# The fade of Mamba's carried state, and scale and shift of the stream's update, on GpSimd instead of VectorE

## The chip, the cores and the metric

One core of a Trainium2 chip runs the whole program. The metric is the device time of one execution in microseconds; the kernel before was run three times. The trace is from one profiled execution, taken by the hardware profiler on that core.

## The reference

The program is one block of a network on a stream of 4 batches by 1024 tokens by 256 features: half of a mixture of experts, a Mamba layer with its own layer norms, and half of the same mixture again. Cut to what matters here:

```python
x = x + 0.5 * _L0_ffn_ref(_layernorm(x, axis=-1), L0_ffn_router_w, L0_ffn_w1, L0_ffn_w2)
x = x + _L0_attn_ref(_layernorm(x, axis=-1), ...)      # the Mamba layer
x = x + 0.5 * _L0_ffn_ref(_layernorm(x, axis=-1), L0_ffn_router_w, L0_ffn_w1, L0_ffn_w2)

def _mamba_block(x, ...):
    mu = jnp.mean(x, axis=-1, keepdims=True)
    var = jnp.mean((x - mu) ** 2, axis=-1, keepdims=True)
    xn = (x - mu) * jax.lax.rsqrt(var + EPS) * ln_w + ln_b
    u = xn @ W_in                                      # z, xBC (convolved, silu), dt (softplus)
    ...
    def step(h, inp):
        x_t, B_t, C_t, dt_t = inp
        dA = jnp.exp(dt_t * A)
        h = h * dA[..., None, None] + jnp.einsum('bh,bhp,bn->bhpn', dt_t, x_t, B_t)
        y = jnp.einsum('bhpn,bn->bhp', h, C_t)
        return (h, y)
    ...
    g = y * jax.nn.silu(z)
    g = g * jax.lax.rsqrt(jnp.mean(g * g, axis=-1, keepdims=True) + EPS) * rms_w
    return x + g @ W_out
```

Since the Mamba layer gets the normed stream and adds its own input back, the stream becomes `x + (x - m) * r` plus the layer's output, that is `x * (1 + r) - m * r`: a scale `1 + r` and a shift `-m * r` for each token.

## The kernel before

The Mamba layer is done in 32 chunks of 128 partitions by 256 features; a chunk is 32 tokens of each of the 4 batches. The recurrence is computed chunk by chunk: inside a chunk by matmuls with decay factors, and from chunk to chunk by the carried state `Hs` (128 partitions by 256 elements).

Each engine has its own function (`mamba_dve` for VectorE, `mamba_pool` for GpSimd, `mamba_act` for ScalarE, `mamba_pe` for TensorE, `mamba_sync` for loads) with the same loop over `i`, and in a turn each issues, in an order written out by hand, pieces of chunks `i - 1` to `i + 4`. Engines run their own list in order and meet by semaphores: `wait_ge(S(name), n)` waits for a count, `then_inc` raises it; `after` is such a wait that is left out for a count of 0. `hold` raises a semaphore of its own just ahead of an instruction of the same engine. DMAs that GpSimd issues stand in its list as instructions.

The lines that matter:

- L1081 `weighted` multiplies the stepped input by a decay, both in SBUF. L1075 `carried` multiplies the carried part of the output, in PSUM, by a decay. L1089 `faded` multiplies the carried state by the chunk's decay `ee`. These three are the start of VectorE's turn.
- L997 to L1001 `stats`: mean and variance of the stream two chunks ahead, in the little tile `ma` (columns 6 and 7 mean and variance, 8 and 9 the two bases of a power). L1150 `deviation`, on GpSimd, raises them to -1/2, into columns 10 and 11. L1006 `norm` makes the doubly normed rows for the matmuls; L1007 and L1008 make scale and shift in columns 12 and 13; L1284 `shifted`, on ScalarE, updates the stream with them.
- L1096 `decays` (four a chunk), L1103 `gate`, L1035 `conv` (15 instructions), L1068, L1041 `silu`, L1047 to L1063 are the rest of VectorE's turn.
- On TensorE: L1451 `inter` reads the carried state, L1473 `state` makes the chunk's own part of the new state once L1075 has emptied the PSUM bank, L1502 transposes the normed rows, L1538 `intra` multiplies inside the chunk.
- On ScalarE: L1290 `normed`, L1358 `finish`, L1297 `out_of_heads` and L1305, the tanh of the convolution, stand in that order.
- On GpSimd: L1170, L1175, L1181, L1186, L1165 issue DMAs that add to SBUF: the carried part to the output, the chunk's own part to the state, the part turned around to the output, an expert's choice to the stream, the layer's output to the stream. L1155 and L1160 make the factor of the gate's root mean square, which L1358 reads.

## Time and profile before

| what | value |
|---|---|
| median of 3 runs | 1253.42 us (1251.99 to 1257.73) |
| the profiled execution | 1250.24 us |
| its span, first to last instruction | 1248.4 us |
| TensorE busy, matmuls | 975.2 us (78%) |
| VectorE busy | 917.3 us (73%) |
| ScalarE busy | 740.8 us (59%) |
| GpSimd busy | 553.4 us (44%) |

Busy times are summed over the whole span, which has three stages with different limits; the Mamba layer takes the part from about 380 to 880 us, and the rows below are from one turn of its loop. In a timeline a row gives the start, the length, the engine, the line, the operation, output and inputs by name, the shapes and, in brackets, the idle time of that engine ahead of the row and what ended it. A row with `x15` merges instructions of one line that stand in a row. A row may start before the end of the row ahead, as the engines overlap the tail of one instruction with the start of the next.

### The profile page before, as it was taken

What the parts mean: (1) busy time and instruction counts of PE and PEld (TensorE: products, weight loads), DVE (VectorE), ACT (ScalarE), POOL (GpSimd) and SP (SyncE); (2) the same over time, 40 slices, a digit from 0 to 9 for tenths busy, and PEclk for the clock granted to TensorE, in tenths of its full rate; (3) what the DMA queues carried; (4) which work ended last, traced back from release to release, by engine and by line L of the source; (5) the groups of instructions that cost most, each with busy time, mean ns of one, the idle gap of its engine ahead of it and who ended that gap; (6) DMA issues with size and microseconds to landing.
All of it is one profiled execution on the core that took longest, in us unless ns stands there. A gap on an engine that the chain in (4) does not pass through costs nothing.

```text
span 1248.4 us, 41818 instructions
## 1 busy us (share of the span) xinstructions
PE 975.2 (78%) x14928; PEld 823.4 (66%) x14928; DVE 917.3 (73%) x2840; ACT 740.8 (59%) x1751; POOL 553.4 (44%) x611
## 2 busy tenths in 40 slices
PE   1218887999928999999988999999533888799981
PEld 1217775999926777777776777777423777699871
DVE  7767555555628999999988999998865755455765
ACT  4435443566627888888877888877432444356540
POOL 4743555333332444444445445443374455533331
PEclk9999898999968999999999999999755988999996
DMA  9784444544334566656656566664324534646876
GB/s 273 246 207 93 103 104 125 108 100 102 85 101 89 113 122 120 118 108 118 122 105 125 112 114 120 120 110 87 65 90 109 102 100 107 137 96 109 189 165 223
DMA packets 205963, 154.25 MB, mean 124 GB/s; under 512 B 122753, under 2 KB 172929, under 8 KB 205633
## 3 DMA queue, kind: packets, MB, share of 16 engines
q0 software_dynamic: 41952, 72.86, 28.0%
q1 hardware_dynamic: 155744, 71.33, 25.1%
q10 hardware_dynamic: 8064, 7.38, 2.1%
q8 instruction: 125, 2.05, 0.7%
q14 instruction: 78, 0.63, 0.2%
HBM read 41.37 MB, written 56.10 MB: 78 GB/s over the span
## 4 chain that ended last, share of the span: by engine, by line
PE 37%; DVE 27%; issue 16%; DMA 7%; POOL 5%; ACT 4%; SPq 3%; another core or an unknown queue 1%; DVEq 0%; POOLq 0%; ACTq 0%
PE bank L769 17%; PE bank L782 15%; DVE lake L1035 7%; DVE arena L1096 4%; DMA lake<-turned_y 2%; DVE q_ L1015 2%; POOL disp L656 2%; DVE lake L1041 2%; ACT lake L1305 1%; DVE lake L1075 1%; PE bank L1425 1%; SPq L702 1%; DVE lake L1063 1%; ACT lake L511 1%; PE bank L567 1%
## 5 line engine op out<-in xcount | busy, mean ns | idle before, releaser
L769 PE MATMUL bank<-arena,weights 128*128 128x128 f16 x3744 | 254.5, 225 | 81.7 <-DMA arena<-disp 48.4
L769 PEld LDWEIGHTS bank<-arena,weights 128*128 x3744 | 232.9, 101 | 95.5 <-issue 92.1
L720 POOL DMA_INDIRECT ychosen<-arena,didx x156 | 157.4, 1009 | 293.1 <-ACT arena L829 146.2
L872 DVE TENSOR_TENSOR arena<-arena 128x512 f32<-128x512 f32 x156 | 107.9, 692 | 191.0 <-ACT arena L818 155.7
L782 PE MATMUL bank<-weights,arena 128*128 x1872 | 241.1, 280 | 3.9 <-issue 3.8
L818 ACT ACTIVATE arena<-bank 128x512 f32<-128x512 f32 x156 | 93.2, 598 | 254.1 <-PE bank L769 131.5
L782 PEld LDWEIGHTS bank<-weights,arena 128*128 128x128 f16 x1872 | 181.6, 101 | 28.1 <-issue 5.6
L656 POOL DMA_INDIRECT disp<-lake,sloti x128 | 132.9, 1039 | 47.6 <-issue 37.8
L1035 DVE SCALAR_TENSOR_TENSOR lake<-lake,vec 128x128 f32<-128x128 f32 x480 | 128.7, 345 | 0.0
L877 DVE TENSOR_TENSOR arena<-arena 128x512 f16<-128x512 f32 x156 | 107.9, 692 | 5.4
L1181 POOL DMA_DIRECT2D lake<-turned_y x32 | 27.8, 870 | 188.8 <-DMA turned_y<-lake 188.8
L822 ACT ACTIVATE arena<-arena 128x512 f16<-128x512 f32 x156 | 98.4, 631 | 5.0
L1096 DVE TENSOR_TENSOR arena<-arena,cb 128x512 f32<-128x512 f32 x128 | 84.7, 684 | 0.2 <-ACT arena L1264 0.2
L1465 PEld LDWEIGHTS bank<-a,arena 128*128 128x128 f16 x2048 | 64.2, 98 | 24.8 <-issue 21.7
L1186 POOL DMA_DIRECT2D X<-yg x64 | 64.6, 1010 | 34.0 <-DMA X<-yg 24.2
L829 ACT ACTIVATE arena<-bank 128x256 f32<-128x256 f32 x156 | 59.1, 379 | 30.8 <-PE bank L782 23.1
L1264 ACT ACTIVATE arena<-bank 128x512 f32<-128x512 f32 x128 | 70.9, 596 | 9.1 <-PE bank L1465 7.8
L1494 PE MATMUL bank<-wo,arena 128*128 128x256 f32 x256 | 65.6, 400 | 10.1 <-ACT arena L1274 10.1
L1465 PE MATMUL bank<-a,arena 128*128 128x64 f16 x2048 | 73.1, 193 | 0.2
L1425 PE MATMUL bank<-xnT,wx 128*128 128x128 f32 x512 | 65.7, 284 | 0.0
L1425 PEld LDWEIGHTS bank<-xnT,wx 128*128 128x128 f32 x512 | 63.1, 201 | 0.0
L1425 PE MATMUL bank<-wz,xnT 128*128 128x512 f32 x128 | 62.8, 613 | 0.0
(176 smaller groups left out, 1897.2 us busy)
## 6 DMA issues: line engine op xcount, KB each, us to landing
arena<-in_w SPq DMA_DIRECT2D x16, 512.0 KB, 8.0
yg<-ychosen SPq DMA_DIRECT2D x32, 256.0 KB, 2.9
X<-yg POOLq DMA_DIRECT2D x64, 128.0 KB, 3.6
arena<-lake SPq DMA_DIRECT2D x128, 64.0 KB, 3.4
lake<-lake POOLq DMA_DIRECT2D x32, 256.0 KB, 4.2
turned_y<-lake SPq DMA_DIRECT2D x128, 64.0 KB, 1.8
lake<-turned_y POOLq DMA_DIRECT2D x32, 256.0 KB, 4.1
lake<-ychosen SPq DMA_DIRECT2D x32, 256.0 KB, 3.8
```

The lines of the kernel that those rows point to most:

```text
L656: pool.indirect_dma_start(disp[g // HG], bass.IndirectOffsetOnAxis(ap=sloti[g % HG][:, i:i + 1], axis=0), drow[g % HG][:, j * ROW:(j + 1) ...
L720: pool.indirect_dma_start(ychosen, bass.IndirectOffsetOnAxis(ap=didx[:, t % NIDX:t % NIDX + 1], axis=0), ysb[n % YB][:, :], None).then_inc ...
L769: mm = pe.matmul(o, chunk(where, 2 * ("hl".index(w) * WN + c * HID + m * P), P), v, start=c == 0 and n_ == 0, stop=c == KD - 1 and n_ == 2)
L782: mm = pe.matmul(down_ps(n), x, chunk(where, 2 * ((2 + "hl".index(w)) * WN + c * D), D), start=c == 0 and n_ == 0, stop=c == KH - 1 and n_ ...
L818: act.activation(hr[n % 2][:, :], up_ps(n)[:, :], ACT.Relu, scale=1.0 / WSCALE).then_inc(S("hr"), 1)
L822: act.activation(hh[n % HB][:, :], hr[n % 2][:, :], ACT.Square).then_inc(S("hh"), 1)
L872: dve.tensor_tensor(hq[n % 2][:, :], hr[n % 2][:, :], hr[n % 2][:, :], ALU.mult).then_inc(S("hq"), 1)
L877: dve.tensor_tensor(hl[n % HB][:, :], hq[n % 2][:, :], hh[n % HB][:, :], ALU.subtract).then_inc(S("hl"), 1)
L1035: dve.scalar_tensor_tensor(out=o, in0=taps(p, c, QT)[:, j], scalar=vc(V_CW, j * DC + c, 1), in1=o, op0=ALU.mult, op1=ALU.add).then_inc(S(" ...
L1096: dve.tensor_tensor(u, u, cb[k % 2][:, g * TG:(g + 1) * TG].unsqueeze(1).to_broadcast([P, NH, TG]), ALU.mult)\
L1425: m = pe.matmul(o, x if tokens_first else ww, ww if tokens_first else x, start=c == 0, stop=last and c == KD - 1)
L1465: m = pe.matmul(o, upto[:, t * P:(t + 1) * P], a16[p][:, n * NH:(n + 1) * NH], start=n == 0, stop=n == 1)
```

## The change

GpSimd gets `faded` at the head of its turn, ahead of `add_carried`, and `shift` behind `add_state`; VectorE loses `faded` and the last two instructions of `norm`. The aggregate of the statistics now waits for the shift of the chunk before; the power waits for the norm and the update of the chunk before; the update waits for the norm too. The lines move with it: the rows of the changed kernel have its own line numbers, up to 10 off those before (there L1155 is the fade, L1176 adds the carried part, L1141 is the power, L1146 and L1147 make scale and shift).

```diff
--- before.py
+++ after.py
@@ -996,6 +996,7 @@
                 dve.wait_ge(S("m_xsum"), 32 * (k + 1))
                 chain.link(dve.bn_stats(ma[:, 0:6], Xk(k)))
                 hold(dve, "dve")
+                after(dve, "m_shift", 2 * k)
                 chain.link(dve.bn_aggr(ma[:, 6:8], ma[:, 0:6]))
                 dve.tensor_scalar(ma[:, 8:9], ma[:, 7:8], EPS, None, ALU.add)
                 dve.tensor_scalar(ma[:, 9:10], ma[:, 7:8], 1.0 + EPS, EPS * EPS, ALU.mult, ALU.add).then_inc(S("m_va"), 1)
@@ -1004,9 +1005,6 @@
                 dve.wait_ge(S("m_ra"), k + 1)
                 after(dve, "m_xm", k)
                 dve.tensor_scalar(xn[:, :], Xk(k), ma[:, 6:7], ma[:, 11:12], ALU.subtract, ALU.mult).then_inc(S("m_xn"), 1)
-                dve.tensor_scalar(ma[:, 12:13], ma[:, 10:11], 1.0, None, ALU.add).then_inc(S("m_shift"), 1)
-                dve.scalar_tensor_tensor(out=ma[:, 13:14], in0=ma[:, 6:7], scalar=-1.0, in1=ma[:, 10:11],
-                                         op0=ALU.mult, op1=ALU.mult).then_inc(S("m_shift"), 1)
 
             def steps(k):
                 p = k % 2
@@ -1081,14 +1079,6 @@
                 dve.tensor_tensor(by_head(dtxw[:, :]), by_head(dtx[k % 2][:, :]), heads(ee[:, NH:2 * NH], HP), ALU.mult)\
                     .then_inc(S("m_dtxw"), 1)
 
-            def faded(k):
-                dve.wait_ge(S("m_inter"), k + 1)
-                dve.wait_ge(S("m_ee"), k + 1)
-                after(dve, "m_state", 16 * k)
-                by_half = Hs[:, :].rearrange("p (h e) -> p h e", e=HP)
-                dve.tensor_tensor(by_half, by_half, ee[:, 2 * NH:].unsqueeze(2).to_broadcast([P, NH // 2, HP]), ALU.mult)\
-                    .then_inc(S("m_Hd"), 1)
-
             def decays(k, g):
                 dve.wait_ge(S("m_L"), 4 * k + g + 1)
                 dve.wait_ge(S("m_cb"), k + 1)
@@ -1106,7 +1096,6 @@
                 if inside(i):
                     weighted(i)
                     carried(i)
-                    faded(i)
                 if inside(i + 2):
                     stats(i + 2)
                 if inside(i):
@@ -1147,7 +1136,24 @@
             def deviation(k):
                 pool.wait_ge(S("m_va"), k + 1)
                 hold(pool, "pool")
+                after(pool, "m_xn", k)
+                after(pool, "m_xm", k)
                 pool.tensor_tensor(ma[:, 10:12], ma[:, 8:10], mhalf[:, 0:2], ALU.pow).then_inc(S("m_ra"), 1)
+
+            def shift(k):
+                pool.wait_ge(S("m_ra"), k + 1)
+                hold(pool, "pool")
+                pool.tensor_scalar(ma[:, 12:13], ma[:, 10:11], 1.0, None, ALU.add).then_inc(S("m_shift"), 1)
+                pool.tensor_scalar(ma[:, 13:14], ma[:, 6:7], ma[:, 10:11], -1.0, ALU.mult, ALU.mult).then_inc(S("m_shift"), 1)
+
+            def faded(k):
+                pool.wait_ge(S("m_inter"), k + 1)
+                pool.wait_ge(S("m_ee"), k + 1)
+                after(pool, "m_state", 16 * k)
+                by_half = Hs[:, :].rearrange("p (h e) -> p h e", e=HP)
+                hold(pool, "pool")
+                pool.tensor_tensor(by_half, by_half, ee[:, 2 * NH:].unsqueeze(2).to_broadcast([P, NH // 2, HP]), ALU.mult)\
+                    .then_inc(S("m_Hd"), 1)
 
             def rms(k):
                 pool.wait_ge(S("m_ss"), k + 1)
@@ -1187,6 +1193,7 @@
 
             for i in range(FIRST, LAST):
                 if inside(i):
+                    faded(i)
                     add_carried(i)
                 if inside(i + 3):
                     add_choice(i + 3, 0)
@@ -1194,6 +1201,8 @@
                     deviation(i + 2)
                 if inside(i):
                     add_state(i)
+                if inside(i + 2):
+                    shift(i + 2)
                 if inside(i - 1):
                     rms(i - 1)
                 if inside(i + 3):
@@ -1281,6 +1290,7 @@
 
             def shifted(k):
                 act.wait_ge(S("m_shift"), 2 * (k + 1))
+                act.wait_ge(S("m_xn"), k + 1)
                 act.activation(Xk(k), Xk(k), ACT.Identity, scale=ma[:, 12:13], bias=ma[:, 13:14]).then_inc(S("m_xm"), 1)
 
             def normed(k):
```

VectorE at the start of a turn, before: `lake<-bank,ee` is `carried`, `Hs<-Hs,ee` the fade, `ma` the little tile of the statistics, `xn` the norm's output; in brackets the semaphores that a row waits for.

```order
L1075 TENSOR_TENSOR lake<-bank,ee 128x512 [waits m_ee,m_inter,m_car]
L1089 TENSOR_TENSOR Hs<-Hs,ee 128x256 [waits m_state,m_ee,m_inter]
L997 BN_STATS ma<-X 128x6 [waits m_xsum]
L999 BN_AGGR ma<-ma 128x2 [waits chain]
L1000 TENSOR_SCALAR ma<-ma 128x1 [waits chain]
L1001 TENSOR_SCALAR ma<-ma 128x1
L1096 TENSOR_TENSOR arena<-arena,cb 128x64x8 [waits m_cb,m_L]
L1103 TENSOR_TENSOR lake<-lake 128x512 [waits m_gz,m_sum]
L1096 TENSOR_TENSOR arena<-arena,cb 128x64x8 [waits m_cb,m_L]
L1006 TENSOR_SCALAR xn<-X,ma 128x256 [waits m_xm,m_ra]
L1007 TENSOR_SCALAR ma<-ma 128x1
L1008 SCALAR_TENSOR_TENSOR ma<-ma 128x1
```

VectorE at the same place now:

```order
L1073 TENSOR_TENSOR lake<-bank,ee 128x512 [waits m_ee,m_inter,m_car]
L997 BN_STATS ma<-X 128x6 [waits m_xsum]
L1000 BN_AGGR ma<-ma 128x2 [waits chain,m_shift]
L1001 TENSOR_SCALAR ma<-ma 128x1 [waits chain]
L1002 TENSOR_SCALAR ma<-ma 128x1
L1086 TENSOR_TENSOR arena<-arena,cb 128x64x8 [waits m_cb,m_L]
L1093 TENSOR_TENSOR lake<-lake 128x512 [waits m_gz,m_sum]
L1086 TENSOR_TENSOR arena<-arena,cb 128x64x8 [waits m_cb,m_L]
L1007 TENSOR_SCALAR xn<-X,ma 128x256 [waits m_xm,m_ra]
L1086 TENSOR_TENSOR arena<-arena,cb 128x64x8 [waits m_cb,m_L] x2
```

The fade is gone from behind `carried` and the two instructions on one element from behind the norm; the aggregate has a wait for `m_shift`.

GpSimd over one turn, before: `X<-arena` or `X<-xo` adds the layer's output, `lake<-lake` the carried part, `X<-yg` an expert's choice, `Hs<-hn` the state, `lake<-turned_y` the turned part.

```order
L1165 DMA X<-arena 128x256 [waits m_xm,m_x]
L1170 DMA lake<-lake 128x512 [waits m_yi,m_yd]
L1186 DMA X<-yg 128x256 [waits m_xsum,m_yg]
L1150 TENSOR_TENSOR ma<-ma,mhalf 128x2 [waits m_va]
L1175 DMA Hs<-hn 128x256 [waits m_Hd,m_hn]
L1155 TENSOR_SCALAR mss<-mss 128x1 [waits m_ss]
L1160 TENSOR_TENSOR mss<-mss,mhalf 128x1 [waits m_ms,m_x]
L1186 DMA X<-yg 128x256 [waits m_xsum,m_yg]
L1181 DMA lake<-turned_y 128x512 [waits m_car,m_yw]
```

GpSimd over the same turn now:

```order
L1171 DMA X<-arena 128x256 [waits m_xm,m_x]
L1155 TENSOR_TENSOR Hs<-Hs,ee 128x256 [waits m_state,m_inter,m_ee]
L1176 DMA lake<-lake 128x512 [waits m_yi,m_yd]
L1192 DMA X<-yg 128x256 [waits m_xsum,m_yg]
L1141 TENSOR_TENSOR ma<-ma,mhalf 128x2 [waits m_va,m_xm,m_xn]
L1181 DMA Hs<-hn 128x256 [waits m_Hd,m_hn]
L1146 TENSOR_SCALAR ma<-ma 128x1 [waits m_ra]
L1147 TENSOR_SCALAR ma<-ma 128x1
L1161 TENSOR_SCALAR mss<-mss 128x1 [waits m_ss]
L1166 TENSOR_TENSOR mss<-mss,mhalf 128x1 [waits m_ms,m_x]
L1192 DMA X<-yg 128x256 [waits m_xsum,m_yg]
L1187 DMA lake<-turned_y 128x512 [waits m_car,m_yw]
```

The fade stands ahead of the adding of the carried part, behind the adding of the layer's output of the chunk before (the first row); the two instructions on one element stand between the addition to the state and the mean square.

## Rows read from the trace of the kernel before

**Rows 1.** Busy time by stretch, one turn; microseconds and (instructions) of each engine:
```profile
601.71:617.46 15.75, 14.70 (x271) 11.56 (x270) 14.88 (x47) 13.33 (x38) 7.59 (x9) 1.00 0.64 119
```

**Rows 2.** Timeline of VectorE; start, length, engine, line, operation, output<-inputs:
```profile
605.85 0.68 DVE L1063 TENSOR_TENSOR lake<-bank,dt 128x512 f32<-128x512 f32 x1
606.63 0.69 DVE L1081 TENSOR_TENSOR lake<-lake,ee 128x512 f32<-128x512 f32 x1
607.24 0.68 DVE L1075 TENSOR_TENSOR lake<-bank,ee 128x512 f32<-128x512 f32 x1
607.84 0.41 DVE L1089 TENSOR_TENSOR Hs<-Hs,ee 128x256 f32<-128x256 f32 x1
...
610.29 0.69 DVE L1096 TENSOR_TENSOR arena<-arena,cb 128x512 f32<-128x512 f32 x1
610.96 0.41 DVE L1006 TENSOR_SCALAR xn<-X,ma 128x256 f32<-128x256 f32 x1
611.29 0.15 DVE L1007 TENSOR_SCALAR ma<-ma 128x1 f32<-128x1 f32 x1
611.36 0.15 DVE L1008 SCALAR_TENSOR_TENSOR ma<-ma 128x1 f32<-128x1 f32 x1
611.42 1.29 DVE L1096 TENSOR_TENSOR arena<-arena,cb 128x512 f32<-128x512 f32 x2
612.62 4.03 DVE L1035 SCALAR_TENSOR_TENSOR lake<-lake,vec 128x128 f32<-128x128 f32 x15
...
617.46 0.83 DVE L1041 SCALAR_TENSOR_TENSOR lake<-lake 128x640 f32<-128x640 f32 x1 [0.21 <-ACT lake L1305]
```

**Rows 3.** Timeline of TensorE, the same turn:
```profile
605.38 0.70 PE L1451 MATMUL bank<-Hs,cm 64*128 64x256 f32 x4
...
607.98 0.65 PE L1473 MATMUL bank<-lake,bt 128*64 128x256 f32 x4 [0.76 <-DVE lake L1075]
...
614.42 0.38 PE L1502 MATMUL bank<-cst,xn 128*128 128x128 f32 x2
```

**Rows 4.** Timeline of ScalarE, the same turn:
```profile
613.10 0.61 ACT L1284 ACTIVATE X<-X,ma 128x256 f32<-128x256 f32 x1
614.85 0.81 ACT L1290 ACTIVATE xnT<-bank,vec 128x128 f32<-128x128 f32 x2 [1.14 <-PE bank L1502]
...
615.70 0.47 ACT L1358 ACTIVATE xo<-bank,mss 128x256 f32<-128x256 f32 x1
616.13 0.60 ACT L1297 ACTIVATE lake<-bank 128x512 f32<-128x512 f32 x1
616.68 0.74 ACT L1305 ACTIVATE lake<-lake 128x640 f32<-128x640 f32 x1
```

**Rows 5.** Timeline of GpSimd, the same turn:
```profile
605.02 1.19 POOL L1165 DMA_DIRECT2D X<-arena  x1
608.47 0.86 POOL L1170 DMA_DIRECT2D lake<-lake  x1 [2.25 <-DVE lake L1075]
...
609.57 1.36 POOL L1150 TENSOR_TENSOR ma<-ma,mhalf 128x2 f32<-128x2 f32 x1
610.31 1.48 POOL L1175 DMA_DIRECT2D Hs<-hn  x1
611.33 1.43 POOL L1155 TENSOR_SCALAR mss<-mss 128x1 f32<-128x1 f32 x1
612.97 0.69 POOL L1160 TENSOR_TENSOR mss<-mss,mhalf 128x1 f32<-128x1 f32 x1 [0.21 <-POOL mss L1155]
```

**Rows 6.** Timelines of VectorE and ScalarE, end of the next turn:
```profile
628.32 4.03 DVE L1035 SCALAR_TENSOR_TENSOR lake<-lake,vec 128x128 f32<-128x128 f32 x15
...
632.65 0.60 ACT L1297 ACTIVATE lake<-bank 128x512 f32<-128x512 f32 x1 [0.78 <-PE bank L1538]
633.15 0.73 ACT L1305 ACTIVATE lake<-lake 128x640 f32<-128x640 f32 x1
```

**Rows 7.** Source view of one decay line; ns min/median/max of one:
```profile
L1096 DVE TENSOR_TENSOR arena<-arena,cb x128: 680/684/695, 387.3 to 884.5; 128x512 f32<-128x512 f32 x128
```

## The prediction

> **What bounds the kernel now.** I read the busy times by stretch first, then the timelines of VectorE, TensorE, ScalarE and GpSimd over one turn of the Mamba loop, then the groups by line for the durations' spread. The turn from one L1041 to the next lasts 15.75 us and VectorE is busy for 14.88 of it, ScalarE for 13.33, TensorE for 14.70, GpSimd for 7.59 [rows 1]. By the shares VectorE is the bound, and work taken off it should pay in full. The timelines say something else: two paths run side by side from one VectorE instruction, L1075 (607.24 to 607.92), and end almost together.
>
> The one path stays on VectorE. After L1075 come the fade L1089, the statistics, the decays, the norm L1006, the two little instructions L1007 and L1008, two more decays and the 15 taps of the convolution, which end at 612.62 + 4.03 = 616.65 [rows 2]. The other leaves VectorE: TensorE idles 0.76 us for L1075, starts L1473 at 607.98 and reaches the transposes L1502 at 614.42 to 614.80; ScalarE has waited 1.14 us for those, runs L1290, L1358 and L1297 in a row, and is through L1297 at 616.13 + 0.60 = 616.73 [rows 3, 4]. Both meet in ScalarE's tanh L1305, which needs the last tap and a free ScalarE. It starts at 616.68, that is 0.03 after the last tap; and the next VectorE instruction, L1041, waits for it, the one idle time of VectorE in the turn (0.21 us) [rows 2, 4].
>
> How early could L1305 have started for ScalarE? One turn later the taps end at 628.32 + 4.03 = 632.35 and L1305 starts at 633.15, with L1297 ending at 633.25: there ScalarE was the last, and L1305 began 0.10 before L1297's record ended [rows 6]. In the turn above this gives 616.73 - 0.10 = 616.63 against 616.68. So the path over TensorE and ScalarE is only 0.05 us shorter than VectorE's. From L1041 to L1075 the loop has VectorE alone, without a gap, and the last three of that stretch are L1063, L1081, L1075 [rows 2].
>
> There is a third path. The norm L1006 starts at 610.96, 0.03 after GpSimd's power L1150 ends (609.57 + 1.36 = 610.93) [rows 2, 5]. VectorE could have been there at about 610.89, since a row starts some 0.08 before the end of the row ahead where nothing waits (L1075 at 607.24, L1081's end at 607.32) and L1096 ends at 610.97 [rows 2]. GpSimd's power does not wait for the statistics: it stands behind the add of the carried part (L1170) and the add of an expert's choice, and L1170 waits for L1075 and starts 0.55 after its end, at 608.47 [rows 5]. Norm, then, hangs on L1075 through GpSimd's queue.
>
> **The change part by part.** *The fade leaves VectorE.* L1075 to L1089 is 0.60 us and L1089 at 607.84 to the next row's start is, by the same overlap, 0.41 - 0.08 = 0.33 us. Times 32 chunks this is 10.6 us of VectorE's time. None of it reaches the end: it only brings the statistics and decays forward by 0.33, and norm still waits for L1150, which stays where it is as long as L1170 does. The idle time moves ahead of L1006 and grows from 0.07 to some 0.40.
>
> *Scale and shift leave VectorE.* L1007 and L1008 start at 611.29 and 611.36 and the decays after them at 611.42, so they cost 0.13 us a turn [rows 2]. This lies behind norm and does shorten VectorE's path, from 616.65 to 616.52, but L1305 finds ScalarE free only at 616.63: 0.05 us is left, and 31 x 0.05 = 1.6 us over the loop; in turns where the taps come later, up to 0.13 each, at most 4 us. In turns like that of rows 6 it gains nothing. I take 1.4 us.
>
> *Scale and shift on GpSimd.* They stand behind the addition to the state, which ends at 610.31 + 1.48 = 611.79 [rows 5]. The nearest row, L1155, an instruction on one element, is through 0.97 after that (611.33 + 1.43 = 612.76). Between 0.3 each (the state's add is out of the way for the second) and 0.97 each they end between 612.4 and 613.7. The cost is none within those ends: ScalarE's L1284, now at 613.10, then starts by 613.75 and ends by 614.4, and L1290 can start only at 614.85 [rows 4]. Behind them in GpSimd's queue wait L1155 and L1160 of the gate's mean square, the second half of the choice, the turned part and the stream's output. L1160 ends now at 612.97 + 0.69 = 613.66 and would end by 615.6; its reader L1358 starts at 615.70. Hidden, with 0.1 us of cover at the worst end; the cost without cover would be the overrun, once a turn. The new waits (of the aggregate for the shift of the chunk before, of the power for norm and update of the chunk before) were met long before: L1284 of this turn ends at 613.7, and the next power would start a turn after 609.57, at 625.3. They cost nothing. Behind the aggregate only VectorE's own next rows are queued.
>
> *The fade on GpSimd.* It now stands ahead of L1170 and waits for L1451 (605.38 + 0.70 = 606.08 by TensorE's row) and for the stream's output L1165 ahead of it in the queue (605.02 + 1.19 = 606.21) [rows 3, 5], so it starts at about 606.3. Its length no row shows. GpSimd's power on one element, L1160, takes 0.69 us [rows 5]; for 255 elements more VectorE's own rate is a lower end, L1075 less L1089, 0.68 - 0.41 = 0.27 us; if its two inputs are read one after another, 0.54. That is 0.96 to 1.23 us, an end at 607.3 to 607.5, a whole microsecond before L1170 starts. Queue and power are not moved, and the state's addition finds the fade done.
>
> What is left is what runs beside it. L1081 starts at 606.63, in the middle of the fade, and both read two tensors from SBUF; L1063 and L1075, before and after, read one of theirs from PSUM (bank) [rows 2]. L1081 is on the part of the loop that has VectorE alone, so a delay of it is paid by L1075, by both paths, in every turn. The nearest row for such company is L1096 at 610.29, which runs beside the power L1150: its 128 runs lie between 680 and 695 ns [rows 7], so the presence of a GpSimd instruction that reads two elements costs under 0.02 us. It says nothing of 256 elements. The lower end of the price is 0 (I exclude a gain: nothing that L1081 waits for is moved). The upper end, where L1081 cannot begin before the fade is over, is 606.3 + 0.96 - 606.63 = 0.63 us. I choose in between: the fixed part of the fade does no harm, as L1096 shows, and the streams exclude each other, so L1081 loses the fade's streaming time, 0.27 to 0.54, middle 0.40. It is my judgment and not a row: no GpSimd instruction in this trace reads a tile of this size beside VectorE. Over 31 turns this is 12.4 us.
>
> The Trainium skill, page "SBUF — State Buffer", section "Who interferes with whom", says that a VectorE instruction with two SBUF inputs contends with a GpSimd instruction that reads SBUF, and that the one which comes second is blocked until the first is done. By that rule the price here would be the upper end, 0.63 us a turn; the runs of L1096 beside the power do not show a block of a whole instruction.
>
> **Sum.** 1250.24 (the profiled execution) - 1.4 + 12.4 = 1261.2 us, 11.0 more than before. The median of the three runs, 1253.42, lies 3.2 above the profiled execution; on it the forecast is 1264 us. With 0.27 and 0.54 for the stall it is 1260 and 1269.
>
> **The rivals.** *No conflict*: L1081 and the fade share nothing that matters, or VectorE goes first and the fade ends 0.6 us later, still ahead of L1170. For it: L1096's narrow spread. Against it: 2 elements there, 256 here. Only the 1.4 us are left: 1252 on the median, no change.
>
> *The whole fade goes first*: L1081 waits for the end of it, 0.63 x 31 = 19.5 us, less 1.4: 1271 to 1272. For it: the fade starts 0.3 us ahead of L1081. Against it: L1096. The Trainium skill, page "GPSIMD Engine Reference", section "3.1 Elementwise — side-by-side cycle accounting", has 4497 ns for an addition of 2048 elements; 256 of them would be an estimated 0.56 us, the fade 1.25 us and this rival 28 us.
>
> *GpSimd becomes the bound*: if the fade lasts more than 608.47 - 606.3 = 2.17 us, three times L1160, the adds, the power and norm all come later by the rest. At 2.6 us that is 0.43 a turn, 13 us, 1265. Also where L1165 runs late a shorter fade is enough, but in few turns.
>
> *VectorE is the bound after all* (the other side): the place is L1305. If TensorE's and ScalarE's path ends with VectorE only because VectorE paces it, it closes up too, and 0.33 + 0.13 = 0.46 us a turn, 14.7 us over 32, are saved: 1239. It decides once L1297 ends before 616.5 and the power before 610.6. For it: VectorE's 14.88 of 15.75. Against it: the turn of rows 6, and that nothing between L1473 and L1297 was seen waiting for VectorE.
>
> **How the numbers follow.** Streams exclude each other 0.42, whole fade first 0.14, GpSimd the bound 0.05: slower, 0.61. No conflict 0.30: within 0.5% (6 us, about what a measurement of this kernel can tell from no change). VectorE the bound 0.09: faster. The range reaches from 1250, which keeps most of "no conflict", to 1276, past "whole fade first" with 0.63; outside stay the 0.09, a few hundredths of "no conflict", and the estimate of 28 us. The likeliest case by itself has 1260 to 1269.
>
> **What would show it.** Right: L1081 (or its successor by name) longer than its 0.69 us, or starting later after the row ahead, by 0.27 to 0.54; the fade on GpSimd starting 0.2 to 0.4 before it; the idle time ahead of norm, put down to the power, grown to some 0.4 us; L1305 starting 0.10 before L1297's end; the turn at 16.1 us. Wrong: L1081 at 0.69 us in its place (then the time is that of "no conflict"), L1170 later than 0.55 after L1075, L1284 or L1358 waiting for GpSimd, or a turn under 15.6 us.

## The result, and the profile after

The changed kernel takes 1262.34 us, the median of 12 runs (1260.07 to 1267.89); the kernel before takes 1251.63 (12 runs, 1247.67 to 1258.55). The ratio is 1.0082, with a 95% interval from 1.006 to 1.0103: about 10 us slower. The profiled execution lasts 1260.59 us, its span 1258.7, against 1250.24 for the profiled execution of before. The ratios, here and below, are not plain quotients of two medians and differ from those by up to 0.2%. Three slow runs are left out of them: 1269.24 and 1275.88 us of v2_early_square, and 1791.59 us of x2_fade_tanh at a granted clock of 0.754.

Most lines have moved in the source. The weighted product, L1081, is L1079 now; the carried product L1075 is L1073; the norm L1006 is L1007; the decays L1096 are L1086, the gate L1103 is L1093, the taps L1035 are L1033, and the first instruction of a turn, L1041, is L1039. On GpSimd the fade is new as L1155, the add of the carried part L1170 is L1176, the first half of the choice L1186 is L1192, the power L1150 is L1141, and scale and shift are L1146 and L1147. ScalarE's tanh L1305 is L1315.

VectorE lost three instructions a turn. To see what it has of that, look at one turn as busy time by stretch, in the columns of [rows 1]:

```profile
605.03:621.39 16.36, 14.77 (x270) 11.56 (x270) 14.91 (x43) 13.23 (x38) 8.73 (x12) 1.00 0.60 115
```

The turn is 16.36 us, where the one in [rows 1] is 15.75. VectorE runs 43 instructions in place of 46 (the 47 of [rows 1] take in the first of the next turn) and is busy for 14.91 us in place of 14.88: fewer instructions, and no less busy time. One of those left has become longer. The same turn on VectorE (start, length, line, output<-inputs, idle before):

```profile
610.01 1.12 DVE L1079 TENSOR_TENSOR lake<-lake,ee 128x512 f32<-128x512 f32 x1
611.06 0.68 DVE L1073 TENSOR_TENSOR lake<-bank,ee 128x512 f32<-128x512 f32 x1
...
613.16 0.69 DVE L1093 TENSOR_TENSOR lake<-lake 128x512 f32<-128x512 f32 x1
613.76 0.68 DVE L1086 TENSOR_TENSOR arena<-arena,cb 128x512 f32<-128x512 f32 x1
615.03 0.41 DVE L1007 TENSOR_SCALAR xn<-X,ma 128x256 f32<-128x256 f32 x1 [0.59 <-POOL ma L1141]
...
616.57 4.02 DVE L1033 SCALAR_TENSOR_TENSOR lake<-lake,vec 128x128 f32<-128x128 f32 x15
...
626.22 0.81 DVE L1079 TENSOR_TENSOR lake<-lake,ee 128x512 f32<-128x512 f32 x1
```

And on GpSimd:

```profile
608.65 1.26 POOL L1171 DMA_DIRECT2D X<-arena  x1
609.50 1.08 POOL L1155 TENSOR_TENSOR Hs<-Hs,ee 128x256 f32<-128x256 f32 x1
612.29 0.88 POOL L1176 DMA_DIRECT2D lake<-lake  x1 [1.71 <-DVE lake L1073]
612.88 1.19 POOL L1192 DMA_DIRECT2D X<-yg  x1
613.44 1.56 POOL L1141 TENSOR_TENSOR ma<-ma,mhalf 128x2 f32<-128x2 f32 x1
...
625.85 0.63 POOL L1155 TENSOR_TENSOR Hs<-Hs,ee 128x256 f32<-128x256 f32 x1
```

Read the two together, at two places.

*Beside the fade.* The fade ends at 609.50 + 1.08 = 610.58, and L1079 at 610.01 + 1.12 = 611.13, which is 0.55 later. Next turn: 625.85 + 0.63 = 626.48, and 626.22 + 0.81 = 627.03, again 0.55. L1079, which takes 0.69 us by itself, ends as if it began its work when the fade is over. It delays L1073, on which both paths stand.

Of the 32 runs of L1079, 13 are like these two: longer than 0.70 us, with an end 0.54 to 0.57 us after the fade's. Eight others are longer too, but there the fade is the one that ends last:

```profile
857.38 1.55 DVE L1079 TENSOR_TENSOR lake<-lake,ee 128x512 f32<-128x512 f32 x1
```

```profile
857.76 1.64 POOL L1155 TENSOR_TENSOR Hs<-Hs,ee 128x256 f32<-128x256 f32 x1
```

L1079 ends at 858.93 and the fade at 859.40, 0.47 later; both are far longer than by themselves. Each of the two kinds makes up about half of what L1079 loses. The last 11 runs are at 0.69 us: six begin 0.49 us or more ahead of the fade, four within 0.13 us of its end, and one (824.74) in the middle of it.

*Ahead of norm.* L1007 starts 0.03 after the power's end, as before, but with 0.59 us of idle time ahead of it. From the start of the carried product to the start of norm it was 610.96 - 607.24 = 3.72 us [rows 2] and is 615.03 - 611.06 = 3.97. The power begins 2.38 us after the carried product's start (2.33 before [rows 2, 5]) and lasts 1.56 us (1.36).

Both stand in the source views (ns of one: minimum/median/maximum, then the stretch), here of after:

```profile
L1079 DVE TENSOR_TENSOR lake<-lake,ee x32: 691/794/1546, 384.2 to 889.7; 128x512 f32<-128x512 f32 x32
...
L1155 POOL TENSOR_TENSOR Hs<-Hs,ee x32: 625/928/1676, 385.2 to 892.1; 128x256 f32<-128x256 f32 x32
...
L1141 POOL TENSOR_TENSOR ma<-ma,mhalf x32: 719/1554/1912, 362.4 to 860.7; 128x2 f32<-128x2 f32 x32
...
L1039 DVE SCALAR_TENSOR_TENSOR lake<-lake x32: 824/826/827, 378.9 to 886.0; 128x640 f32<-128x640 f32 x32
```

and of before:

```profile
L1150 POOL TENSOR_TENSOR ma<-ma,mhalf x32: 712/1352/1905, 362.8 to 850.6; 128x2 f32<-128x2 f32 x32
...
L1041 DVE SCALAR_TENSOR_TENSOR lake<-lake x32: 824/826/828, 379.3 to 875.2; 128x640 f32<-128x640 f32 x32
```

The last row of each measures the loop: from the first to the last start of a turn it takes 875.2 - 379.3 = 495.9 us before and 886.0 - 378.9 = 507.1 after, 11.2 us more over 31 turns. So all of the loss lies in the loop. The groups by line give the share of the longer L1079 (busy us, mean ns | idle us), and the waits of after that of norm (us, times, longest):

```profile
L1079 DVE TENSOR_TENSOR lake<-lake,ee 128x512 f32<-128x512 f32 x32 | 28.4, 887 | 3.3
```

```profile
DVE xn L1007 <- POOL ma L1141: 18.0, 26, 1.7
```

```profile
DVE xn L1006 <- POOL ma L1150: 5.1, 6, 1.3
DVE lake L1103 <- DMA lake<-turned_y: 3.6, 6, 1.4
```

(the last fence is of before). 32 times 0.69 is 22.1 us, so L1079 is stretched by 28.4 - 22.1 = 6.3 us in all. Norm comes 0.25 later; two instructions behind it, worth 0.13, are gone, and the taps begin 0.13 later (616.57 - 611.06 = 5.51 us after the carried product's start, 612.62 - 607.24 = 5.38 before): some 31 x 0.13 = 4 us, taken from this one turn. Together that is about 10 of the 11.2; about 1 us is not assigned to anything.

### The profile page after: what moved, and what is told of

The parts are those of the page before. It is cut to its first block, busy times and chain, and to the rows that moved or that the text cites. A ratio compares the mean times of both kernels' runs of the same rounds, so it can differ in the third digit from the quotient of the medians.

```text
span 1258.7 us, 41944 instructions
## 1 busy us (share of the span) xinstructions
PE 977.2 (78%) x14928; PEld 825.0 (66%) x14928; DVE 909.4 (72%) x2744; ACT 740.8 (59%) x1751; POOL 601.8 (48%) x707
## 4 chain that ended last, share of the span: by engine, by line
PE 33%; DVE 24%; issue 17%; POOL 7%; DMA 6%; SPq 6%; ACT 4%; another core or an unknown queue 2%; POOLq 0%; DVEq 0%; ACTq 0%
PE bank L769 14%; PE bank L782 12%; DVE lake L1033 7%; SPq L702 3%; POOL ma L1141 3%; DVE arena L1086 2%; DVE q_ L1013 2%; PE bank L1435 2%; DVE lake L1039 2%; POOL disp L656 2%; ACT lake L1315 2%; DMA lake<-turned_y 2%; DVE lake L1073 1%; DVE lake L1061 1%
## 5 line engine op out<-in xcount | busy, mean ns | idle before, releaser
L782 PE MATMUL bank<-weights,arena 128*128 x1872 | 236.6, 278 | 1.1 <-issue 1.0
L1033 DVE SCALAR_TENSOR_TENSOR lake<-lake,vec 128x128 f32<-128x128 f32 x480 | 128.8, 344 | 0.0
L1187 POOL DMA_DIRECT2D lake<-turned_y x32 | 28.4, 887 | 182.2 <-DMA turned_y<-lake 182.2
L1086 DVE TENSOR_TENSOR arena<-arena,cb 128x512 f32<-128x512 f32 x128 | 84.7, 684 | 1.1 <-ACT arena L1273 1.1
L1475 PEld LDWEIGHTS bank<-a,arena 128*128 128x128 f16 x2048 | 65.2, 98 | 27.0 <-issue 22.1
L1192 POOL DMA_DIRECT2D X<-yg x64 | 66.6, 1041 | 20.4 <-DMA X<-yg 12.2
```

Source lines behind the costliest of these rows:

```text
L782: mm = pe.matmul(down_ps(n), x, chunk(where, 2 * ((2 + "hl".index(w)) * WN + c * D), D), start=c == 0 and n_ == 0, stop=c == KH - 1 and n_ ...
L1033: dve.scalar_tensor_tensor(out=o, in0=taps(p, c, QT)[:, j], scalar=vc(V_CW, j * DC + c, 1), in1=o, op0=ALU.mult, op1=ALU.add).then_inc(S(" ...
L1086: dve.tensor_tensor(u, u, cb[k % 2][:, g * TG:(g + 1) * TG].unsqueeze(1).to_broadcast([P, NH, TG]), ALU.mult)\
L1475: m = pe.matmul(o, upto[:, t * P:(t + 1) * P], a16[p][:, n * NH:(n + 1) * NH], start=n == 0, stop=n == 1)
```

## The experiments

Theory A: the loss is two things that come from GpSimd and VectorE both reading two tensors, the stretch of L1079 and a power that ends later. Theory B, the main rival: company of any kind on GpSimd, or its longer queue, costs the time; each expectation words it for its own run. Ratios are to runs of the kernel before on the same chip.

**The two halves of the change, alone.** In e1_fade_only the fade goes to GpSimd, and scale and shift stay on VectorE (the diff's lines on shift are undone):

> Only the fade moves to GpSimd; scale and shift stay on VectorE, and the power has no new waits. The changed kernel lost 11 us against the kernel before. Theory A (reads of SBUF exclude each other: GpSimd's fade holds up the two-input L1079, and VectorE's two-input decays, which now run a third of a microsecond earlier, hold up GpSimd's power): the weighted product has a mean near 0.89 us as in the changed kernel, the power a median near 1.55 us instead of 1.35, norm comes 0.26 later; without the 0.13 us that leaving scale and shift saves, the loop loses more than the changed kernel does: +12 to +14 us on the kernel before. Theory B (the power is longer because of its two new waits or of the little instructions behind it in the queue): the power is back at 1.35 and the loss is the stretch of the weighted product alone, +5 to +7 us.

Measured 1260.31 us, ratio 1.0094 (1.0071 to 1.0117). Source rows:

```profile
L1081 DVE TENSOR_TENSOR lake<-lake,ee x32: 692/852/1522, 385.6 to 892.3; 128x512 f32<-128x512 f32 x32
...
L1141 POOL TENSOR_TENSOR ma<-ma,mhalf x32: 711/1561/1917, 364.5 to 863.0; 128x2 f32<-128x2 f32 x32
```

In e2_shift_only it is the other way round: `faded` is VectorE's again, as before, and scale and shift are GpSimd's.

> Only scale and shift move to GpSimd, with all the new waits; the fade stays on VectorE. Theory A: VectorE's decays lie beside the power as in the kernel before, so the power stays at a median of 1.35 us and the weighted product at 0.69; the time is that of the kernel before within 2 us, or up to 3 us less. Theory B (new waits or the instructions on one element cost): the power is near 1.55 and the time 1 to 4 us above the kernel before. A third way (the update of the stream or the factor of the mean square comes late): ScalarE waits for GpSimd ahead of the update or ahead of the scaled output, +3 us or more.

Measured 1246.55 us, ratio 0.9983 (0.9962 to 1.0004): no difference that can be told.

```profile
L1079 DVE TENSOR_TENSOR lake<-lake,ee x32: 691/693/694, 387.8 to 879.7; 128x512 f32<-128x512 f32 x32
...
L1150 POOL TENSOR_TENSOR ma<-ma,mhalf x32: 717/1373/1924, 366.4 to 851.7; 128x2 f32<-128x2 f32 x32
```

The fade brings both marks, the 852 ns of the weighted product and the 1561 of the power, and the whole loss; scale and shift bring neither.

**Only the company taken away.** e3_fade_behind_weighted is the changed kernel, with the fade held until the weighted product is done:

```diff
                 pool.wait_ge(S("m_ee"), k + 1)
+                pool.wait_ge(S("m_dtxw"), k + 1)
                 after(pool, "m_state", 16 * k)
```

> The changed kernel, with one wait more: the fade on GpSimd waits for the weighted product. Theory A: the fade now runs beside VectorE's instruction with one input in PSUM; the weighted product is at 0.69 in all 32 chunks, the fade near 0.65 us and still over before the carried part is added; the power stays long (1.55). Loss +3 to +6 us on the kernel before, about half of that of the changed kernel. If the stretch does not come from the two reads meeting, the weighted product keeps its spread up to 1.5 us and the time stays near 1262. If the later fade pushes the queue, the carried part's add starts later than 0.55 us after its wait and the time is above 1262.

Measured 1250.79 us, ratio 1.003 (1.001 to 1.005).

```profile
L1079 DVE TENSOR_TENSOR lake<-lake,ee x32: 692/693/694, 380.6 to 876.6; 128x512 f32<-128x512 f32 x32
...
L1156 POOL TENSOR_TENSOR Hs<-Hs,ee x32: 622/623/1021, 381.6 to 878.2; 128x256 f32<-128x256 f32 x32
...
L1141 POOL TENSOR_TENSOR ma<-ma,mhalf x32: 717/1560/1915, 359.5 to 848.3; 128x2 f32<-128x2 f32 x32
...
L1039 DVE SCALAR_TENSOR_TENSOR lake<-lake x32: 824/825/827, 375.8 to 873.2; 128x640 f32<-128x640 f32 x32
```

The stretch is gone from all 32 runs and more than half of the loss with it. The fade now runs beside L1073, which reads one tensor from PSUM, and takes 0.62 us at the median; L1073 is not longer for it (0.69 us at most). The power is as long as ever, 1560, and 0.3% remain: the two causes are separate. Their sizes are known only roughly. By the ratios the stretch is worth some 6.5 us and the rest 3.7, with 1.2 to 6.2 by its interval; the loop in this run's profile takes 873.2 - 375.8 = 497.4 us, only 1.5 more than before.

**What of GpSimd's work does it.** Two kernels add to the kernel before an instruction that nothing needs, at the place of the fade; its result is not used. d1_extra_read has one with two inputs of 128x256:

```diff
+                pool.tensor_tensor(rest[0], rest[1], rest[2], ALU.mult).then_inc(S("m_dummy"), 1)
```

> The kernel before, with one GpSimd instruction more at the head of its turn, of the fade's size and with two SBUF inputs, on columns that nothing else uses then (its result is not used); VectorE keeps all its work. Theory A (reads exclude each other): the weighted product L1081 is stretched to a mean near 0.89 us (+6 us), and if GpSimd's DMAs come 0.05 us later as in the runs with the fade, the power misses the gap between two of VectorE's instructions and ends 0.55 us after the second, 4.27 after the start of the carried product, as with the filler: +0.5 us a turn more; together +15 to +25 us. Theory B (what costs is the longer GpSimd queue or the fade's dependencies): the weighted product stays at 0.69 and the time within 3 us of the kernel before.

Measured 1272.08 us, ratio 1.0179 (1.0144 to 1.0215).

```profile
L1081 DVE TENSOR_TENSOR lake<-lake,ee x32: 692/890/1524, 384.7 to 900.5; 128x512 f32<-128x512 f32 x32
...
L1150 POOL TENSOR_TENSOR ma<-ma,mhalf x32: 712/1892/1896, 362.9 to 872.5; 128x2 f32<-128x2 f32 x32
```

d2_extra_write has one that only writes, 768 columns:

```diff
+                pool.memset(arena[:, experts_end - YB * D - HB * HID // 2:experts_end - YB * D], 1.0).then_inc(S("m_dummy"), 1)
```

> The same place, but the GpSimd instruction more is a memset of 768 columns: it writes and reads nothing. Theory A (it is the reads that exclude each other): the weighted product stays at 0.69 us in all 32 chunks; the time is that of the kernel before within 3 us, unless the DMAs behind it shift so that the power misses its gap (then the power ends at 4.27 and the loss is 10 to 18 us without any stretch of the weighted product). If any GpSimd instruction beside it holds VectorE up, the weighted product is stretched as by the read.

Measured ratio 1.0003 (0.9981 to 1.0025).

```profile
L1081 DVE TENSOR_TENSOR lake<-lake,ee x32: 692/692/694, 384.4 to 878.2; 128x512 f32<-128x512 f32 x32
...
L1150 POOL TENSOR_TENSOR ma<-ma,mhalf x32: 710/1356/1946, 362.9 to 850.8; 128x2 f32<-128x2 f32 x32
```

A GpSimd instruction that reads stretches L1081 (890) and moves the power (1892); one that writes does neither (692, 1356), though the memset overlaps L1081 in 30 of the 32 turns and is no shorter (0.73 us at the least, the reading one 0.72). That strikes out theory B: company and a longer queue alone cost nothing. What the memset lacks is the two inputs; it also differs in operation, and no run separates the two. The Trainium skill, page "SBUF — State Buffer", section "Who interferes with whom", says that a VectorE instruction with two SBUF inputs contends with a GpSimd instruction that reads SBUF, "not with one that only writes it". These two runs agree with it.

**Why the power is late.** Two rows of before that stand between those of [rows 2] and [rows 5], VectorE's gate and GpSimd's choice:

```profile
609.68 0.68 DVE L1103 TENSOR_TENSOR lake<-lake 128x512 f32<-128x512 f32 x1
```

```profile
609.01 1.18 POOL L1186 DMA_DIRECT2D X<-yg  x1
```

The gate ends at 609.68 + 0.68 = 610.36 and the power at 610.93, 0.57 later. After the change, the decay L1086 ends at 613.76 + 0.68 = 614.44 and the power at 615.00, 0.56 later. Both are VectorE instructions that read two tensors from SBUF. The reading of theory A: the power, of 2 elements, gets its turn when such an instruction ends. Before, the choice ahead of it is through at 609.01 + 1.18 = 610.19, in time for the gate's end; after, the choice is through at 612.88 + 1.19 = 614.07, the gate has ended at 613.16 + 0.69 = 613.85, and the power waits out one more decay. With the fade gone from VectorE the gate ends 0.33 earlier relative to the carried product, and GpSimd's queue does not come earlier with it.

How much of the power's record is this wait? In one turn of before VectorE stands idle until the power is done:

```profile
677.88 0.41 DVE L1006 TENSOR_SCALAR xn<-X,ma 128x256 f32<-128x256 f32 x1 [1.31 <-POOL ma L1150]
```

```profile
675.92 1.18 POOL L1186 DMA_DIRECT2D X<-yg  x1
676.49 1.35 POOL L1150 TENSOR_TENSOR ma<-ma,mhalf 128x2 f32<-128x2 f32 x1
```

The power lasts 1.35 us there too, while VectorE is idle for 1.31 us, and ends 677.84 - 677.10 = 0.74 after the choice is through. In the turn above it is 610.93 - 610.19 = 0.74 as well, so there the kernel before does not pay for the gate. After the change it is 615.00 - 614.07 = 0.93: the wait for the decay costs 0.19 us. The other 0.06 of the 0.25 is that the choice is through 3.01 us after the carried product's start, not 2.95.

e4_filler puts an idle multiply of 128x256 where the fade had been on VectorE, to bring the gate back to its old place:

```diff
                     carried(i)
+                    filler(i)
...
+            def filler(k):
+                dve.tensor_tensor(rest[0], rest[1], rest[2], ALU.mult)
```

> The changed kernel, with an instruction of the fade's size on VectorE in the fade's old place, on columns that nothing else uses then (its result is not used). It puts VectorE's decays back to where they lay beside the power. Theory A: the power returns to a median near 1.35 and norm to 3.7 us after the start of the carried product; the stretch of the weighted product stays (mean 0.89); more work on VectorE makes the kernel faster by 2 to 5 us than the changed one, +5 to +8 on the kernel before. Theory B (new waits, or the fade on GpSimd slows the power): the power stays at 1.55 and the time at that of the changed kernel or above it.

Measured 1264.09 us, ratio 1.0142 (1.0114 to 1.0171): slower than the changed kernel (1.0082), where theory A had it faster; theory B allowed the time, but with a power of 1.55 us, and it is 1.89. VectorE's timeline:

```profile
601.91 0.68 DVE L1098 TENSOR_TENSOR lake<-lake 128x512 f32<-128x512 f32 x1
602.51 0.68 DVE L1091 TENSOR_TENSOR arena<-arena,cb 128x512 f32<-128x512 f32 x1
603.78 0.41 DVE L1007 TENSOR_SCALAR xn<-X,ma 128x256 f32<-128x256 f32 x1 [0.59 <-POOL ma L1147]
```

and GpSimd's:

```profile
601.29 1.18 POOL L1198 DMA_DIRECT2D X<-yg  x1
601.86 1.89 POOL L1147 TENSOR_TENSOR ma<-ma,mhalf 128x2 f32<-128x2 f32 x1
```

The choice is through at 602.47, 0.12 before the gate's end (601.91 + 0.68 = 602.59); in the kernel before it is 0.17 before. The power misses the gate's end and ends 0.56 after the decay's (603.19, 603.75), 1.89 us long and 1.28 after the choice, a wait of 0.54. So it ends the same time after a VectorE instruction here too, and GpSimd's queue came too late by some hundredths. Those come from GpSimd's own DMA issues: in the kernel before, two of them are 609.01 - 608.47 = 0.54 us apart, after the change 612.88 - 612.29 = 0.59. At the median it is 0.54 in e2 and d2 as well, and 0.58 or 0.59 in e1, e3, e4 and d1, the kernels with a two-input GpSimd instruction ahead of them in the queue; why, stays open.

**Who ends the second path.** The prediction let ScalarE's own queue end it. e5_scalar_order, the kernel before with ScalarE's `last_taps` and `finish` ahead of `normed`, changes that queue:

```diff
-                    normed(i + 2)
                     last_taps(i + 2)
                 if inside(i - 1):
                     finish(i - 1)
+                if inside(i + 2):
+                    normed(i + 2)
```

> The kernel before, with ScalarE's order alone changed: the copy of the last taps and the scaled output come ahead of the normed rows, in the time in which ScalarE waits for the transposes. It shortens the path over TensorE and ScalarE by about 0.3 us a turn. If both paths were as close as the prediction says (0.05 us), VectorE's path then ends alone and nothing is gained: within 2 us of the kernel before, except for the few turns in which ScalarE was last. If TensorE's and ScalarE's path were the real bound, 0.2 to 0.3 us a turn would be saved: 6 to 9 us.

Measured ratio 1.0003 (0.9981 to 1.0025). ScalarE's timeline, VectorE's carried product in the same turn, and the wait that stands out:

```profile
601.96 0.60 ACT L1297 ACTIVATE lake<-bank 128x512 f32<-128x512 f32 x1 [0.34 <-PE bank L1539]
602.50 0.74 ACT L1305 ACTIVATE lake<-lake 128x640 f32<-128x640 f32 x1
```

```profile
593.07 0.68 DVE L1075 TENSOR_TENSOR lake<-bank,ee 128x512 f32<-128x512 f32 x1
```

```profile
ACT lake L1297 <- PE bank L1539: 17.4, 31, 1.6
```

ScalarE now idles 0.34 us ahead of L1297, as in 31 turns it idles there, and L1297 starts where it did: 601.96 - 593.07 = 8.89 us after the carried product, 616.13 - 607.24 = 8.89 before [rows 2, 4]. TensorE, not ScalarE, sets that end. As the path did not get shorter, the time of this run does not tell which of the two paths holds the turn.

**Can the gain be had?** Five more kernels tried to keep the work, or a part of it, on GpSimd and pay for neither. v1_all_gaps is e3 with the power ahead of the first half of the choice, and e5's order:

```diff
+                if inside(i + 2):
+                    deviation(i + 2)
                 if inside(i + 3):
                     add_choice(i + 3, 0)
-                if inside(i + 2):
-                    deviation(i + 2)
```

> The changed kernel, with the fade behind the weighted product, GpSimd's power ahead of the add of an expert's choice, and ScalarE's order as in the run on ScalarE's order. Theory A: the fade meets no instruction with two SBUF inputs, the power reads behind the first of VectorE's decays and ends near 2.75 us after the start of the carried product (2.19 + 0.55); norm starts when VectorE gets there, at 3.3 instead of 3.7; the taps end near 8.9 instead of 9.4 and ScalarE's path at 9.1: 0.3 us a turn less than the kernel before, -7 to -11 us. If the changed kernel lost its time in another way than by reads that meet, it stays above the kernel before.

Measured 1274.52 us, ratio 1.0207 (1.017 to 1.0244). The mean square's power L1167 on GpSimd, VectorE's taps and the ScalarE instruction behind them:

```profile
616.64 3.09 POOL L1167 TENSOR_TENSOR mss<-mss,mhalf 128x1 f32<-128x1 f32 x1 [0.21 <-POOL mss L1162]
```

```profile
615.26 4.02 DVE L1033 SCALAR_TENSOR_TENSOR lake<-lake,vec 128x128 f32<-128x128 f32 x15
```

```profile
619.81 0.47 ACT L1369 ACTIVATE arena<-bank,mss 128x256 f32<-128x256 f32 x1 [2.83 <-issue]
```

An instruction on one element lasts 3.09 us: it came up among the taps and ends at 619.73, 0.45 after the last of them (615.26 + 4.02 = 619.28), and ScalarE idles 2.83 us. v2_early_square therefore keeps e3's wait and e5's order, and puts GpSimd's queue as power, state, mean square, scale and shift, both halves of the choice:

> The run with all gaps, with GpSimd's queue in another order: power, addition to the state, factor of the mean square, scale and shift, and only then the two adds of a choice. In that run the mean square's power lasted 3 us whenever it began after the sixth tap of the convolution, and ended with the taps; now it begins before the taps. Theory A (reads meet, and the later ten taps leave no gap): that power is back at 0.7 us, the scaled output no longer waits for it, norm stays at 3.4 us after the start of the carried product, the taps end at 8.9 and the turn is 0.25 to 0.35 us shorter than before: -7 to -11 us on the kernel before. If the 3 us came from GpSimd's longer queue or from ScalarE's new order, the power of the mean square stays long and the time above the kernel before.

Measured 1260.12 us, ratio 1.0051 (1.0021 to 1.0082).

```profile
ACT X L1294 <- POOL ma L1147: 20.2, 29, 1.3
DVE lake L1093 <- DMA lake<-turned_y: 12.3, 23, 1.6
```

The mean square's power is through in 0.78 us (the median), as expected, but the gain is not there: ScalarE's update now waits for the shift (20.2 us, 29 times), and VectorE's gate for the transfer of the turned part. v3_fade_on_vector is v2 with the fade back on VectorE:

> The same, but the fade stays on VectorE; scale and shift are on GpSimd, and both orders as in the run beside it. It shows what the fade's move is worth where nothing meets it. Theory A: VectorE reaches norm at 3.7 instead of 3.4, the taps end near 9.3 instead of 8.9, 0.1 to 0.2 us a turn less than the kernel before: -3 to -6 us; so the fade's move, free of meetings, is worth some 4 us here. If the fade on GpSimd always costs, this one is the faster of the two.

Measured ratio 1.0071 (1.0041 to 1.01); the wait of the update for the shift is there as well:

```profile
ACT X L1292 <- POOL ma L1156: 24.8, 29, 1.4
```

So the fade is not what holds that queue back. x1_shift_tanh is e2 with ScalarE's tanh ahead of the output of the heads, which should start the next turn earlier:

```diff
-                if inside(i):
-                    out_of_heads(i)
                 if inside(i + 1):
                     tanh_conv(i + 1)
+                if inside(i):
+                    out_of_heads(i)
```

> The run with scale and shift alone on GpSimd (fade on VectorE), and on ScalarE the tanh of the convolution ahead of the copy out of the heads, so that it no longer waits for TensorE's matmuls inside the chunk. In the run on ScalarE's order the copy out of the heads started at the same 8.89 us after the carried product although ScalarE was free earlier; so it is TensorE that it waits for. If so, the tanh now follows the last tap, 9.33 instead of 9.44, and the turns in which those matmuls came late no longer hold VectorE: 0.15 to 0.3 us a turn, -5 to -9 us on the kernel before. If the turn is set elsewhere (the little instructions' or the DMAs' landing), within 3 us of the kernel before.

Measured 1258.19 us, ratio 1.0041 (1.002 to 1.0062). x2_fade_tanh is the same swap on e3, with both halves of the choice at the end of GpSimd's queue:

> The changed kernel with the fade behind the weighted product, the tanh ahead of the copy out of the heads, and GpSimd's queue as power, addition to the state, scale and shift, mean square, the two adds of a choice. Theory A: no long read meets a VectorE instruction with two SBUF inputs; norm starts at 3.4 to 3.6 instead of 3.7, the taps end at 8.9 to 9.2 and the tanh follows: -8 to -14 us on the kernel before, and less than the run beside it. If the fade on GpSimd, or the queue with both choices at its end, costs in another place, it is slower than the run beside it.

Measured 1260.37 us, ratio 1.0055 (1.0031 to 1.0078). The wait of x1:

```profile
DVE lake L1101 <- DMA lake<-turned_y: 14.4, 23, 2.3
```

and that of x2:

```profile
DVE lake L1093 <- DMA lake<-turned_y: 25.8, 30, 2.0
```

In the kernel before that wait is 3.6 us, 6 times. The output of the heads starts a chain of its own: ScalarE's L1297, the turned copy by DMA, GpSimd's issue of its addition, the gate. It has hardly any slack, and an output that comes one tanh later shows up at the gate: in x1 14.4 us where e2, without the swap, has 2.6 us in 5 turns. In x2 it is not the swap alone, since v2 has 12.3 us without it. No kernel of the study beats the one before by more than the measurement is uncertain.

## Why the prediction came out as it did

The forecast of 1264 us is 1.7 above the median, and direction and place were right. Several steps were not, and that the sum came so close is luck, as their errors partly cancel.

- **"What is left is what runs beside it": right in place, mis-sized.** L1081 beside the fade is where most of it is lost, and e3 and d1 show it. The term was 0.40 x 31 = 12.4 us; it measured 6.3. The forecast let every turn lose the fade's streaming time; the turns are of three kinds instead. In 13 of the 32 runs L1079 waits for the whole fade: it ends 0.54 to 0.57 after the fade's end, which is the rival *the whole fade goes first* in kind. In eight both are longer than by themselves and the fade ends last, and 11 stay at 0.69 us; no case foresaw these. L1096 beside the power, on which I leaned against that rival [rows 7], could not show it: in the kernel before the power fits in behind the gate and neither is longer, and when such a meeting has a price, after the change, it is the power that pays.
- **"The fade on GpSimd": too long.** 0.96 to 1.23 us, from L1160's 0.69 plus a rate. It takes 0.62 to 0.63 with no two-input VectorE instruction beside it; longer records in the changed kernel begin while the DMA issue ahead is still in its row (608.65 + 1.26 = 609.91, and 609.91 + 0.63 = 610.54 for an end at 610.58), and the longest, of some 1.64, end 0.47 after L1079. The estimate of 1.25 us is further off. L1160's 0.69 was no good measure of a fixed part, since e3's fade of 256 elements is shorter.
- **"Queue and power are not moved": wrong.** L1176 starts 0.55 after the carried product's end, as said (611.06 + 0.68 = 611.74, 612.29). But the power ends 0.25 later. I had taken its place as set by GpSimd's queue alone. The 0.33 us that leave VectorE move the gate and the decays beside the power, and it now waits 0.19 for a decay; the choice ahead of it comes 0.06 later as well. This is some 4 us, where the sum had none.
- **"Scale and shift leave VectorE": the gain of 1.4 us is not there.** It is swallowed by the later norm, and e2, which has it alone, measures no difference. It is not excluded at that size: e2's interval reaches to 0.9962.
- **"Scale and shift on GpSimd", the saved time of the fade: as said.** The update on ScalarE waits for the shift in few turns, and VectorE's saved time went into idle time ahead of norm: 0.40 was forecast and 0.59 measured, with the wait for the power grown from 5.1 to 18.0 us.
- **The end of the second path: right in time, wrong in cause.** e5 shows that L1297 waits for TensorE as soon as ScalarE has time. Nothing in the sum hung on it, since the path ends at the same place.
- **The rival "VectorE is the bound after all"** fell: VectorE is as busy in a turn as before, 14.91 us, because of the stretch, and in e3, without it, the time still isn't under that of before.

So the sum 12.4 - 1.4 = 11.0 stands against 6.3 + 4 and some 1 unassigned, the 4 being what is left after the 0.13 us that scale and shift save. A first term twice too large hid a second cause that had been set to zero. The turn was forecast at 16.1 us from one of 15.75; over the loop the mean goes from 495.9/31 = 16.0 to 507.1/31 = 16.4.

What stays open: why L1079 and the fade are both longer in eight turns, up to 1546 ns for L1079, though some of its records begin before the fade's do; why GpSimd's issues are 0.59 apart rather than 0.54; how the loss divides exactly between stretch and power; the last 1 us.

## What to carry to other kernels

Before moving work from VectorE to GpSimd, list the VectorE instructions with two SBUF inputs that will run beside it: where they meet, one of the two waits for the other, in some turns here both are longer, and a busy share does not show it. Where a GpSimd instruction on a few elements takes over a microsecond, first find a turn in which VectorE is idle beside it; what it takes longer elsewhere is a wait, and a shift of VectorE's order by a few tenths can make it wait for the end of the next instruction. And work taken from an engine counts only as far as the other chains that end beside it come earlier as well; here there were three.

## What the runs showed that was not expected

- GpSimd's power on two elements has a median of 1.35, 1.56 or 1.89 us, by the kernel. The 1.35 is what it takes behind the choice's issue with no VectorE instruction beside it; the longer ones end 0.56 us after the end of a VectorE instruction with two SBUF inputs in both turns read above.
- Among VectorE's 15 taps, which follow each other without a gap that the profile shows, a GpSimd instruction on one element can be shut out until the last is over: 3.09 us for L1167. In v1 it takes 0.72 us where it starts 0.58 us into the taps (462.93 against 462.35) and 3.09 where it starts 1.37 into them (427.35 against 425.98). Why the first taps let it in and the later do not, the records do not tell.
- A memset of 768 columns on GpSimd beside the same VectorE instructions costs nothing (692 ns at the median, 694 at most).
